# A graph network's fourth layer: edges without dynamic state, a half turn's order turned round, one instruction per head and pair for the running sum

**Profiler page.** The page is one execution under the profiler, slowest core; times in us unless marked ns, Lnnn a source line. Parts: engine busy times, 40 slices in busy tenths (PEclk is TensorE's granted clock), DMA queues, the critical chain, the costliest instruction groups (busy, mean ns, idle before and its releaser), DMA issues. The chain is left out here.

```text
span 12337.2 us, 153202 instructions
## 1 busy us (share of the span) xinstructions
PE 6142.2 (50%) x36088; PEld 5518.2 (45%) x36089; DVE 6642.9 (54%) x22586; ACT 1953.3 (16%) x4929; POOL 7694.1 (62%) x7858
## 2 busy tenths in 40 slices
PE   1003344334344435888888523323224477777775
PEld 0003333333344434666666422222223377777775
DVE  4883222222577786767767442222223566666665
ACT  0002222222222222222222100000000111111111
POOL 0006777777555546777777347777772377777775
PEclk9997666666666668999999756666665566566665
DMA  0304455455433324555555612222223222222227
GB/s 19 120 11 140 156 156 156 156 156 157 127 92 88 88 74 132 151 149 152 153 150 150 108 45 54 54 54 54 54 54 23 61 73 71 71 73 71 73 71 63
DMA packets 1188288, 1191.08 MB, mean 97 GB/s; under 512 B 263868, under 2 KB 984081, under 8 KB 1187892
## 3 DMA queue, kind: packets, MB, share of 16 engines
q0 software_dynamic: 250368, 580.54, 18.5%
q1 hardware_dynamic: 937520, 607.41, 17.6%
q10 hardware_dynamic: 132, 0.83, 0.0%
HBM read 843.48 MB, written 344.68 MB: 96 GB/s over the span
## 5 line engine op out<-in xcount | busy, mean ns | idle before, releaser
L912 POOL DMA_INDIRECT buf<-node_rows,buf x3504 | 3582.7, 1022 | 1364.5 <-issue 1050.4
L1354 POOL DMA_INDIRECT buf<-node_rows_ln,buf x1728 | 1722.8, 997 | 562.9 <-issue 493.4
L607 POOL DMA_INDIRECT edge_rows_by_src<-buf x1728 | 1693.4, 980 | 551.2 <-issue 526.0
L926 PE MATMUL psum<-buf 128*128 128x129 f32 x3456 | 647.8, 373 | 1616.1 <-DMA buf<-node_rows,buf 1616.1
L926 PEld LDWEIGHTS psum<-buf 128*128 128x128 f32 x3456 | 629.5, 286 | 1634.5 <-issue 1175.2
L936 DVE TENSOR_TENSOR buf<-buf,psum 128x129 f32 x864 | 251.4, 291 | 1576.8 <-PE psum L926 1469.2
L1006 POOL TENSOR_SCALAR buf<-buf 128x128 f32<-128x128 f32 x880 | 692.6, 810 | 652.7 <-PE psum L1056 621.1
L942 PE MATMUL psum<-buf 128*128 128x128 f32 x1728 | 370.0, 371 | 1304.9 <-DVE buf L905 1304.9
L1992 PE MATMUL psum<-buf 128*128 128x132 f32 x3456 | 661.4, 377 | 489.3 <-DVE buf L2062 489.3
L942 PEld LDWEIGHTS psum<-buf 128*128 128x128 f32 x1728 | 300.5, 197 | 1325.2 <-issue 1325.2
L1992 PEld LDWEIGHTS psum<-buf 128*128 128x128 f32 x3456 | 643.5, 288 | 538.1 <-issue 538.1
(11 more groups left out here) (305 smaller groups left out, 12699.8 us busy)
## 6 DMA issues: line engine op xcount, KB each, us to landing
buf<-edge_rows_by_src SPq DMA_DIRECT2D x114, 1056.0 KB, 7.6
buf<-edge_rows_by_src SPq DMA_DIRECT2D x110, 1024.0 KB
buf<-in_edge_attr SPq DMA_DIRECT2D x864, 128.0 KB
buf<-loc_rows_by_dst SPq DMA_DIRECT2D x112, 512.0 KB
buf<-loc_rows_by_src SPq DMA_DIRECT2D x110, 512.0 KB, 5.2
buf<-node_rows,buf POOLq DMA_INDIRECT x3504
running_sums<-buf SPq DMA_DIRECT2D x108, 512.0 KB, 3.3
edge_rows_by_src<-buf SPq DMA_DIRECT2D x139, 260.0 KB, 2.6
```

The costliest lines, as they stand in the source:

```text
L607: nc.gpsimd.indirect_dma_start(rows, bass.IndirectOffsetOnAxis(ap=at[:, h, t:t + 1], axis=0), st[:, h, t, :], None).then_inc(scattered[h], 16)
L912: nc.gpsimd.indirect_dma_start(rows[:, t, 0:used], None, table, bass.IndirectOffsetOnAxis(ap=stage[:, t:t + 1], axis=0)).then_inc(sem, 16)
L926: last = nc.tensor.matmul(ps[:, q // 3, (q % 3) * W:(q % 3) * W + width], oh[:, 2 * q + s, :], rows[:, 2 * q + s, 0:width], start=(s == 0) ...
L1354: nc.gpsimd.indirect_dma_start(xn[:, j, t, :], None, table1, bass.IndirectOffsetOnAxis(ap=stage[:, j // 4, at:at + 1], axis=0)).then_inc(g ...
```

**Timings so far.**

| | before |
|---|---|
| median of three runs | 12329.71 us |
| profiled execution, its own time | 12339.0 us |
| its span | 12337.2 us |
| busy over the span: PE, DVE, ACT, POOL | 50%, 54%, 16%, 62% |
| in 10000 to 12000 us (layer 3's edges) DVE instructions | 4446 |
| in 11000 to 11500 us busy: PE | 391.95 us |
| DVE | 332.62 us |
| ACT | 80.29 us |
| POOL | 381.41 us |
| granted PE clock there, and share of DMA | 0.61, 0.26 |

**Computes.**

```python
h = jnp.maximum(_layernorm(x, axis=-1), 0.0)
x = x + _L3_gnn_ref(h, edge_index, W, att_src, att_dst, bias)
# _L3_gnn_ref, N = 6250, H = 4, OUT = 32
src = jnp.concatenate([edge_index[0], loop])      # loop = arange(N)
dst = jnp.concatenate([edge_index[1], loop])
h = (x @ W.T).reshape(N, H, OUT)
a_src = (h * att_src).sum(-1)
a_dst = (h * att_dst).sum(-1)
alpha = jax.nn.leaky_relu(a_src[src] + a_dst[dst], 0.2)
amax = jax.ops.segment_max(alpha, dst, num_segments=N)
ex = jnp.exp(alpha - amax[dst])
denom = jax.ops.segment_sum(ex, dst, num_segments=N)
msg = h[src] * (ex / denom[dst])[:, :, None]
return jax.ops.segment_sum(msg, dst, num_segments=N).reshape(N, H * OUT) + bias
```

**Modification.**

`agg` and `seg` are no longer read and written at block numbers. The destinations' scores are spread to all pairs beforehand (`adst`, by products in `l3_nodes`); the maximum is carried from half to half in `run`; the running sums go into a ring of 16 pairs, are scaled and added by one instruction per head and pair, restart at a block's first pair through the fence (factor 0), and each half of the ring is written to DRAM (`running3`). The end fetches the last pair's row of each block from there and merges the node's own edge. Each half's order is turned: PE does `sum_tops(n+1)`, total(n), turn packed(n+2), spread(n+1), turn tops(n+2). The weights lie also in PSUM, where the weighing reads them, and the weighing and the turned one-hot are made in four instructions each. The steps that have no name in the new code stand as comments in the diff.

```diff
 def l3_nodes(...):                      # added behind the node table
+                act.wait_ge(score_turned, 1)
+                for k in range(HEADS):
+                    nc.scalar.copy(score_rows[:, k, :], psW[0:NB, k * P:(k + 1) * P]).then_inc(score_kept, 1)
+                for k in range(HEADS):
+                    for half in range(2):
+                        act.wait_ge(spread_out, 2 * k + half + 1)
+                        nc.scalar.copy(adst[:, half * NC_:(half + 1) * NC_, k:k + 1].rearrange("p q o -> p (q o)"), psD[:, half, 0:NC_]).then_inc(spread_kept, 1)
...
-                ch.link(nc.vector.tensor_copy(c["agg"][:], tab[:]))
-                ch.link(nc.vector.memset(scores_of(c["agg"][:]), 1.0))
 def l3_edges(...):                      # SyncE, each half
+                        sp.wait_ge(added[PAIRS - 1], R * i + (h + 1 + C))
+                        sp.dma_start(running3[:, bass.ds(R * PAIRS * i + PAIRS * h, PAIRS), :], ring[:, PAIRS * (h % 2):PAIRS * (h % 2) + PAIRS, :]).then_inc(kept[h], 16)
 # ScalarE, each half
-                    for q in range(PAIRS):
-                        last = nc.scalar.copy(now[:, b, q, :], flat(seg[:, bass.ds(blocks[q], 1), :]))
-                    for q in range(PAIRS):
-                        act.wait_ge(written, 8 * m + (q + 1))
-                        act.sem_inc(writing, 1)
-                        nc.scalar.copy(flat(seg[:, bass.ds(blocks[q], 1), HEADS:]), by_pair(run[:, b, 1:])[:, :, q]).then_inc(written, 1)
+                        nc.scalar.activation(share.rearrange("p t h o -> p t (h o)"), z[:], ACT.Exp).then_inc(weights, 1)
+                        nc.scalar.activation(scores_of(rows[:, h]), z[:], ACT.Exp).then_inc(columns, 1)
+                        nc.scalar.copy(new[:, b, :, 0:HEADS], adst[:, bass.ds(R * PAIRS * i + PAIRS * (h + 2), PAIRS), :]).then_inc(had, 1)
+                        nc.scalar.copy(loc_st[:, h], c["loc"][:, bass.ds(R * HALF * i + HALF * (h + R), HALF)]).then_inc(loc_staged, 1)
+                        nc.scalar.copy(ring[:, PAIRS * c1:PAIRS * c1 + PAIRS, W:].rearrange("p q k -> p k q"), run[:, c1, :, 1:])
 # TensorE, order of a half
-                        sum_tops(n + 1, (h + 1) % 2, (h + 1) % R)
-                        spread(n, h % 2)
-                        turn_packed(n + 2, h % 2)
-                        pe.wait_ge(added, 16 * n + 1)
-                        total(n, h)
-                        turn_tops(n + 2, h % 2)
+                        # sums of tops (n+1), total (n), packed turned (n+2), spread (n+1), tops turned (n+2)
 # VectorE, order of a half
-                        turn(n + 1, ...); hot_of(... 0, HALF // 2 ...); raise_max(n + 1, ...); pack(n + 2, ...)
-                        hot_of(... HALF // 2, HALF // 2 ...); score(n, h); top(n + 2, ...); weigh(n, h); add(n, ...)
+                        # score (n), hot first half, weigh (n), turn (n+1), raise_max (n+1), pack (n+2), hot second half, top (n+2), add (n)
 # weigh and turn
-                    nc.vector.tensor_tensor(f, f, bc(heads(rows[:, h])[:, :, :, HEAD_DIM:HW], [P, HALF, HEADS, HEAD_DIM]), ALU.mult).then_inc(weighted, 1)
-                    nc.vector.tensor_scalar(turned[:, b, :], locs[:, s, :], number[:], None, ALU.is_equal).then_inc(turned_hot, 1)
+                        for t in range(0, HALF, 4):
+                            f = features(rows[:, h, t:t + 4])
+                            last = nc.vector.tensor_tensor(f, f, bc(share[:, t:t + 4], [P, 4, HEADS, HEAD_DIM]), ALU.mult)
+                        for k in range(0, HALF * P, 4 * P):
+                            last = nc.vector.tensor_scalar(turned[:, b, k:k + 4 * P], locs[:, b, k:k + 4 * P], number[:], None, ALU.is_equal)
 # add
-                        nc.vector.tensor_tensor(a, a, bc(factor[:, b, q, :].unsqueeze(2), [P, HEADS, HW]), ALU.mult).then_inc(added, 1)
-                        nc.vector.tensor_tensor(a, a, sums(q).rearrange("p (h k) -> p h k", h=HEADS), ALU.add).then_inc(added, 1)
+                            for k in range(HEADS):
+                                head = slice(k * HW, (k + 1) * HW)
+                                last = nc.vector.scalar_tensor_tensor(ring[:, to, head], ring[:, was, head], factor[:, b, q, k:k + 1], sums(q)[:, head], ALU.mult, ALU.add)
+                            last.then_inc(added[q], 1)
 def l3_finish(...):                     # SyncE and ScalarE issue 49 fetches between them
+                for k in range(KB):
+                    eng.dma_start(agg[:, b + k:b + k + 1, :], running3[:, bass.ds(pairs[k], 1), :]).then_inc(loaded, 16)
...
+                nc.vector.tensor_tensor(sums, sums, each(of_run), ALU.mult)
+                ch.link(nc.vector.tensor_tensor(own_rows, own_rows, each(of_self), ALU.mult))
+                ch.link(nc.vector.tensor_tensor(sums, sums, own_rows, ALU.add))
+                ch.link(nc.vector.tensor_tensor(heads(x[:]), heads(x[:]), sums, ALU.add))
```

More of the change, by code:

```diff
@@ L225, in rank_phase @@
         fetching, fetched, putting, put, passed = (sem() for _ in range(5))
-        asked, answered, given, hearing, stored, reloading = (sem() for _ in range(6))
+        asked, answered, given, hearing, stored, reloading, listed_last = (sem() for _ in range(7))
         assert ET % G == 0 and E_LAST % 2 == 0
@@ L1790, in _ @@
                 mm_tensor(nc, pe, m, c["ident"], [wT[:]])
+                pe.wait_ge(tabled, 1)
+                for k in range(HEADS):
+                    last = nc.tensor.transpose(psW[0:NB, k * P:(k + 1) * P], seg[:, :, k], c["ident"][:])
+                last.then_inc(score_turned, 1)
+                pe.wait_ge(matched, 1)
+                for k in range(HEADS):
+                    pe.wait_ge(score_kept, k + 1)
+                    for half in range(2):
+                        if k:
+                            pe.wait_ge(spread_kept, 2 * k + half - 1)
+                        nc.tensor.matmul(psD[:, half, 0:NC_], score_rows[:, k, :], is_block[:, half * NC_:(half + 1) * NC_], start=True, stop=True).then_inc(spread_out, 1)
             @block.vector
@@ L1859, in l3_edges @@
[L1859 to L1867, removed]
+        (staged, gathering, loc_staged, numbered, cleared, blank, blanked, hot, turned_hot, packs, packs_turned, climb, topped, tops_turned, selected,
+         tops_summed, had, missing, lifted, shifted, sloped, raised, renewed, dropped, falls, factors, expanded, scored, leaked, zed,
+         weights, columns, weighted, turning) = (sem() for _ in range(34))
@@ new lines, in l3_edges, with lead, inside, over_bodies @@
+        got, loc_got, mark_got, kept = ([sem() for _ in range(R)] for _ in range(4))
+        summed, added = [sem() for _ in range(3)], [sem() for _ in range(PAIRS)]
+        sums = lambda q: psA[:, q // 3, (q % 3) * W:(q % 3 + 1) * W]
+        C = 3
+        def lead(eng, semaphore, ahead):
+            if C > ahead:
+                eng.sem_inc(semaphore, C - ahead)
+        def inside(i, h, ahead):
+            return not isinstance(i, int) or 0 <= R * i + h + ahead < NH
+        def over_bodies(eng, step, first):
+            for h in range(R + first, R):
+                step(-1, h)
+            with eng.Fori(0, NH // R - 1) as i:
+                for h in range(R):
+                    step(i, h)
+            for h in range(R):
+                step(NH // R - 1, h)
@@ new lines, in marks_of @@
+                def marks_of(half, s):
+                    sp.dma_start(marks[:, s], fences[bass.ds(half * PAIRS, PAIRS), :].unsqueeze(1).broadcast_to([PAIRS, HEADS, BY_PAIR])).then_inc(mark_got[s], 16)
+                for s, bias in enumerate((16, 16, 32, 32)):
+                    sp.sem_inc(kept[s], bias)
+                for s in (1, 2, 3):
+                    sp.sem_inc(loc_got[s], 16)
+                for s in (2, 3):
+                    sp.sem_inc(mark_got[s], 16)
+                for s in range(R):
+                    marks_of(s, s)
@@ L1881, in _ @@
+                for s in range(2):
+                    loc_of(s, s)
+                sp.wait_ge(cleared, 1)
+                sp.dma_start(running3[:, NPAIR:NPAIR + 1, :], ring[:, 2 * PAIRS - 1:2 * PAIRS, :]).then_inc(blank, 16)
+                sp.wait_ge(blank, 16)
+                sp.sem_inc(blanked, 1)
                 with sp.Fori(0, NH // R) as i:
                     for h in range(R):
-                        sp.wait_ge(turned_hot, R * i + (h + 1))
+                        sp.wait_ge(turned_hot, R * i + (h + 1 + C - 2))
+                        loc_of(R * i + (h + 2), (h + 2) % R)
@@ L1893, in _ @@
                 nc.gpsimd.iota(number[:], [[1, 1]], base=0, channel_multiplier=1, allow_small_or_imprecise_dtypes=True).then_inc(numbered, 1)
-                for m in range(R - 1):
-                    pool.wait_ge(staged, m + 1)
+                for h in range(R):
+                    pool.wait_ge(staged, h + 1)
                     pool.sem_inc(gathering, 1)
```

(117 more changed lines are left out.)

381 lines of the change are left out of this document (203 added, 178 removed).

**Predicted.** The prediction took POOL's gathers to bound layer 3's edges: 22.5 - 20.7 = 1.8 us a half over 108 halves saves 194 us, fixed costs add 55, so 12330 - 194 + 55 = 12190 us, range 12060 to 12320.

**Outcome.** New time over old: 0.9846, so faster.

The kernel after takes 12129.52 us (median of 8 runs, 12126.04 to 12140.33), the kernel before in the same series 12326.45 us. The ratio is 0.9846 with an interval of 0.9835 to 0.9857: 197 us less. The profiled execution spans 12128.7 us against 12337.2; that of the kernel before was one of its slowest, so differences between the two profiles add up to 208.5 us and not to 197.

What follows compares the result with a forecast made beforehand.

Steps and rivals of the forecast that it cites:

- POOL's pace decides: Layer 3's edges: POOL's 16 gathers with pauses need 22.2 us a half and set the pace; removing PE's wait alone brings little.
- the small 75 us: Layer 3's edges before: POOL waits for PE only 75.0 us in all, cited for POOL setting the pace.
- The collisions of the weighing with the gathers go away: Layer 3's edges: most stretching of gathers (2.90 us beside the weighing, 0.94 alone) goes, with PSUM weights and four pieces.
- TensorE at about 19.3 us: PE in a half of layer 3: 17.5 us of work plus transposes and short waits, as sums of tops cover the weighing.
- 22.5 us a half before: Layer 3's edges before: 4446 DVE instructions at 50 a half are 89 halves in 2000 us.
- 20.7 us a half after: Layer 3's edges after: POOL's floor of 16 x 1.25 = 20.0 us, and 20.7 with some collisions left.
- 194 us: Layer 3's edges: the saving forecast from 22.5 - 20.7 = 1.8 us a half over 108 halves.
- 55 us of fixed costs: Added outside the halves: 35 us for the end's fetch, about 10 for merge passes, some 10 for spreading destinations' scores.
- Two instructions a pair become four short ones: DVE's sums in layer 3: two instructions of 0.3 us a pair become four short ones; DVE keeps 15 to 18 us.
- The rival: Layer 3's gathers stay stretched at 22.2 us a half, ring writes add traffic: 12370 us; slower by over 0.2%, chance 0.10.

**Why the prediction was right, and where its steps were off.**

Forecast: 12190 us, range 12060 to 12320; measured 12129.52, from 12326.45, ratio 0.9846 (0.9835 to 0.9857).

**The main cause.** Two limits lay close together in the halves of layer 3's edges (16 tiles each, 108 halves): GpSimd's 16 gathers, which with their pauses took 22.3 us a half as VectorE's long instructions stretched them, and the round through TensorE and VectorE, which took 22.6 us in the old order even with short gathers (TensorE's products 17.2 us, its wait for the weighing 4.6). Together they made 23.0. The change lowered both, and most of the gain needs both. With the gathers shortened alone (weights read from PSUM, long instructions cut in four, old order) the kernel took 12320 us against 12317, and the edges shortened by 25 us in the profile. With the new code and its new order but the long instructions kept it took 12287 us against 12317, with the edges 104 us shorter. With both the ratio is 0.9846 and the edges are 280 us shorter, from 2563.9 to 2283.6 us; a half fell from 23.0 to 20.4 us. With everything but the order the kernel was slower than before, ratio 1.0048. Whether the new order would gain as much with the maxima and sums still kept at block numbers was not run.

**Step by step.**

- "POOL's pace decides", so taking TensorE's wait away alone would bring little. Half right. The new code with the new order and the stretched gathers brought little, 30 us. But shortening the gathers alone brings nothing either: GpSimd's wait for TensorE then grew from 75.0 to 260.6 us. The prediction took the small 75 us as a sign that the round through TensorE had room. It had hardly any: with short gathers a half still took 22.6 us, 0.4 less than before.
- The collisions of the weighing with the gathers go away. Right. The mean gather fell from 1093 to 973 ns, and the longest of layer 3 from 3.05 us to 1.33. Cutting into pieces, done first, carries most of it: the time went from 12287 to 12166 us with the weights still read from the gathered rows, and PSUM on top gave some 37.
- TensorE at about 19.3 us, since the sums of tops cover the weighing. Right in kind: its products take 17.5 us a half as before, and its wait for the weighing fell from 4.5 to 1.5 us. Turned so, it no longer holds GpSimd up.
- 22.5 us a half before. Mis-sized: it divided VectorE's instructions by 50, and a half has 51; by the gathers (1042 in 1500 us, 16 to a half) it was 23.0.
- 20.7 us a half after. 20.4 measured. The two sizes together made 194 us out of what was 280 in the profiles: the largest error of the sum. (The profiled execution of the kernel before was some 12 us slower than its median, so the 280 is a little high.)
- 55 us of fixed costs. Mis-sized the other way in part: the end grew by 25.8 us and the preparation by 0.3, where 45 for fetch and merge and 10 for spreading the destinations' scores were expected. In the timeline the spreading (9755.96 to 9770.8) runs beside the store of the node table, ahead of the edges' start at 9771.3, and the bias is added under the fetches. Another 45.7 us, which no term held, appeared ahead of layer 3, 34.6 of it in layer 1's gathers; its cause is open, and among kernels with the same earlier code that point moved from 9573 to 9634 us. With these, 280.3 - 25.8 - 0.3 - 45.7 is the 208.5 us between the spans. That the forecast came within 61 us is luck in part: the halves and the fixed costs were both off to one side, by 86 and 29 us, and the 45.7 us made up for some of it.
- Two instructions a pair become four short ones at no great price to VectorE. Right that it does not matter, and VectorE stayed in the forecast 15 to 18 us (busy 80% of 20.4 us), but they are no gain either: 6.15 us a half in place of 5.3, and with the two-instruction form put back the kernel took 12120 us, ratio 0.9841.
- The rival, gathers stretched at 22.2 us a half and 12370 us (its terms give 12353, 12330 - 32 + 55; the rest was left for the ring's writes without a number). The run with the long instructions kept made its condition true, and a half then took 22.1 us; but the time was 12287 us, since the old halves had taken 23.0 and not 22.5, the end cost less, and the ring's writes to DRAM did not stretch the undisturbed gathers, which stayed at 0.94 us with the DMA share up from 0.26 to 0.37.

The Trainium skill, "SBUF — State Buffer", section "SBUF: two separate sides", says that VectorE and GpSimd share a pair of ports as an exclusive lock. A VectorE instruction takes it in a two-port mode or, against a GpSimd instruction that reads SBUF, with two inputs in SBUF, and whichever comes second blocks for the whole instruction. The traces agree: with both inputs in SBUF, in the gathered rows, a gather that began 0.21 us after the start of the 2.29 us weighing ended 0.82 us behind its end, nearly a whole gather of 0.94 us; with one input in PSUM the gathers kept 0.94 us. With four pieces of 0.68 us, both inputs in SBUF, a gather that began 0.27 us after the first piece took 1.22 us, so it ended some 0.8 us behind that first piece: one piece held it and the next three did not. One row asks for more than the rule: in the new order with the long instructions a gather was held past the weighing and through the 1.27 us instruction behind it, 3.32 us in all.

**What to carry to other kernels.**

When two engines' rounds lie close together, a small wait of one for the other does not show how much room there is: add up what each needs for a step by itself, and expect a change of only one of them to bring the difference and no more. Where GpSimd issues gathers, cut VectorE's long instructions with two operands in SBUF, and put one operand in PSUM if there is room. Cutting took VectorE's weighing from 2.29 to 2.52 us with both operands in SBUF, and to 2.47 us with one in PSUM, so it is the cutting that costs the 8 to 10%; cutting it and the one-hot beside it shortened the 16 gathers of a half from 17.2 to 16.2 us, and PSUM on top of it to 15.6 us. Put the step that another engine waits for at the head of the turn, behind work of the waiting engine that is ready. With everything else of the change in place that was worth 2.7 us a half and 272 us in all (12440 against 12168 us in one series), and nothing of the rest gained without it.

**What was not expected of the hardware.**

Cutting an instruction is enough to let a gather through. The four pieces of the weighing follow each other at once, 2.52 us in all with both operands in SBUF, and the gather beside them takes 1.22 us; beside one uncut instruction of 2.29 us it took 2.90 us.

TensorE's clock moves within a half. The stretches of the kernel after that hold a spread, the sums of tops and the total that follow it, and a spread late in the stage (columns: the stretch in us, its length, TensorE's busy time and instructions, the granted clock with 1.00 for 2.4 GHz and 0.50 for 1.2 GHz, the DMA share, GB/s):

```profile
11003.30:11006.90 3.60, 3.60 (x35) 1.00 0.17 42
11007.60:11013.90 6.30, 6.30 (x32) 0.55 0.32 102
11016.60:11023.00 6.40, 6.40 (x32) 0.59 0.27 80
11959.10:11965.80 6.70, 6.70 (x33) 0.50 0.96 84
```

The same 32 products of the spread took 3.64 us at 1.00 and 6.83 us at 0.50. Before the fast spread TensorE had worked through the total with a pause of 0.36 us in between; before the slow one, and the two short transposes ahead of it, it had waited 6.26 us. The spread's total fell from 712.2 us in the kernel before to 480.4, though its products are unchanged, but nothing was won by it: the sums of tops rose from 513.6 to 732.5 us, and the three groups together took 1887.2 us before and 1890.1 after. In either order the group that comes next behind the total is the short one. GpSimd sets the pace here, so this does not show in the time, and no run isolates it.
